# An early-fusion transformer block: weight transposes in the prologue, a bitwise and, five tables of order, a ring of three sums

**Profile.** One profiled execution on the slowest core, in us unless ns is written; L12 is line 12 of the kernel. 1 busy time (PEld: TensorE's weight loads), 2 busy tenths in 40 slices (PEclk: granted clock), 3 DMA queues, 4 the chain that ended last, 5 costly groups with the idle time before them and its releaser, 6 DMA issues.

```text
span 4529.0 us, 78729 instructions
## 1 busy us (share of the span) xinstructions
PE 4423.0 (98%) x26589; PEld 3321.9 (73%) x26589; DVE 3226.5 (71%) x7716; ACT 2289.0 (51%) x5638; POOL 2956.3 (65%) x1806
## 2 busy tenths in 40 slices
PE   6999999999999999999999999999999999999997
PEld 4667777777777777777777777777777777777776
DVE  6568777687776877768687776877768677686755
ACT  2554554455544545545555544555545455455542
POOL 1776666666666666666666666666666666666661
PEclk7999999999999999999999999999999999999998
DMA  2111111111101111111111111111111111111000
GB/s 60 36 40 31 33 38 35 38 29 31 47 26 40 33 33 39 33 33 39 38 29 33 40 33 38 29 32 46 27 40 32 34 39 33 33 39 39 23 22 18
DMA packets 156563, 157.33 MB, mean 35 GB/s; under 512 B 66573, under 2 KB 147972, under 8 KB 156164
## 3 DMA queue, kind: packets, MB, share of 16 engines
q1 hardware_dynamic: 156163, 152.29, 13.4%
HBM read 59.25 MB, written 19.65 MB: 17 GB/s over the span
## 4 chain that ended last, share of the span: by engine, by line
PE 87%; DVE 5%; DMA 2%; ACT 2%; issue 1%; SPq 1%; POOL 1%; ACTq 0%; DVEq 0%; POOLq 0%
PE o_ps L872 24%; PE work L758 13%; PE scores L853 13%; PE scores L855 11%; PE work L824 7%; PE work L808 4%; PE work L785 3%; PE work L749 3%; PE work L742 2%; DVE part_max L1022 2%; DMA k_a<-k_a 2%; DVE h_out L1067 1%; PE work L776 1%; PE work L813 1%; ACT probs L960 1%
## 5 line engine op out<-in xcount | busy, mean ns | idle before, releaser
L1250 POOL TENSOR_TENSOR sums<-sums,probs 128x736 f32<-128x736 f32 (+3 forms) x1344 | 2372.5, 1765 | 692.4 <-ACT probs L960 565.2
L960 ACT ACTIVATE probs<-scores 128x368 f32<-128x368 f32 (+3 forms) x3456 | 1459.4, 475 | 1666.6 <-PE scores L855 1598.0
L1022 DVE TENSOR_REDUCE part_max<-work 128x1 f32<-128x368 f32 (+3 forms) x3456 | 1635.4, 530 | 388.1 <-PE work L758 377.3
L853 PE MATMUL scores<-q_a,k_a 128*128 128x368 f32 (+3 forms) x3456 | 1207.3, 349 | 29.2 <-ACT probs L960 21.9
L872 PE MATMUL o_ps<-probs,values 128*64 128x368 f32 (+1 forms) x6912 | 1151.8, 477 | 0.0
L855 PE MATMUL scores<-q_b,k_b 128*128 128x368 f32 (+3 forms) x3456 | 1142.8, 331 | 0.0
L758 PE MATMUL work<-k_a,q_a 128*128 128x368 f32 (+3 forms) x3456 | 925.1, 353 | 16.8 <-DMA k_a<-k_a 11.7
L872 PEld LDWEIGHTS o_ps<-probs,values 128*64 128x64 f32 (+1 forms) x6912 | 462.2, 136 | 534.4 <-issue 476.3
L853 PEld LDWEIGHTS scores<-q_a,k_a 128*128 128x128 f32 (+1 forms) x3456 | 633.6, 183 | 208.1 <-issue 88.6
L758 PEld LDWEIGHTS work<-k_a,q_a 128*128 128x128 f32 (+1 forms) x3456 | 590.0, 185 | 187.7 <-issue 143.3
L855 PEld LDWEIGHTS scores<-q_b,k_b 128*128 128x128 f32 (+1 forms) x3456 | 636.4, 184 | 13.9 <-issue 3.7
(11 more groups left out here) (185 smaller groups left out, 4415.7 us busy)
## 6 DMA issues: line engine op xcount, KB each, us to landing
sums<-inverse_rows SPq DMA_DIRECT2D x190, 184.0 KB
k_a<-k_a SPq DMA_DIRECT2D x128, 184.0 KB, 2.8
q_b<-q_a SPq DMA_DIRECT2D x128, 184.0 KB, 5.3
k_a<-k_a SPq DMA_DIRECT2D x64, 183.0 KB, 2.7
q_b<-q_a SPq DMA_DIRECT2D x64, 183.0 KB, 7.0
resid_rows<-heads_t SPq DMA_DIRECT2D x16, 576.0 KB, 4.5
h_out<-resid_rows SPq DMA_DIRECT2D x16, 576.0 KB, 8.6
heads_t<-in_pe_table_dram SPq DMA_DIRECT2D x16, 512.0 KB
```

What stands on the lines that cost most here:

```text
L853: nc.tensor.matmul(o, k_a[p % 2][i][:, t * P:t * P + n], q_a[p % 2][i][:, c0:c0 + cw], start=True, stop=False)
L960: nc.scalar.activation(probs[0:n, slot(s), i, 0:cw], scores[0:n, h % SB, 0:cw], ACT.Exp, scale=DH ** -0.5).then_inc(probs_ready, 1)
L1022: nc.vector.tensor_reduce(part_max[0:n, i * IMG + j if j < IMG else 2 * IMG + i, c:c + 1], w[0:n, 0:keys], AX.X, ALU.max).then_inc(drained ...
L1250: nc.gpsimd.tensor_tensor(acc, acc, probs[0:n, slot(s), :, 0:cw], ALU.add).then_inc(sums_done, 1)
```

**Old kernel.**

| | before |
|---|---|
| time, median of 3 runs | 4525.51 us (4525.02 to 4526.53) |
| time of the profiled execution | 4530.92 us |
| its span | 4529.0 us |
| TensorE busy | 4423.0 us (98%) |
| VectorE busy | 3226.5 us (71%) |
| GpSimd busy | 2956.3 us (65%) |
| ScalarE busy | 2289.0 us (51%) |

**Computes.**

```python
segments = jnp.cumsum((t > 39990).astype(jnp.int32), axis=1) % 8      # of the text tokens
h = concat([x @ W_tok + pe, concat([pos, nest[nesting], seg[segments]]) @ W_txt])
y = layernorm(h)
q, k, v = y @ wq[h], y @ wk[h], y @ wv[h]                  # 8 heads of 64
h = h + concat_heads(softmax(q @ k.T / 8) @ v) @ head_kernel
f = layernorm(h) * scale + bias
a, g = split(f @ shared_in_w.T);  out = (silu(a) * g) @ shared_out_w.T + shared_out_b
a, g = split(f @ expert_in_w.T);  he = silu(a) * g
routed = cnt @ expert_out_bias
for e in range(8):                                          # comb: top 2 gates of the chosen group
    routed = routed + comb[:, e:e + 1] * (he @ expert_out_weight[e].T)
h = h + out + routed
```

**Change tried.** The transposes of the FFN weights leave the setup and become seven units "w" of the BEFORE segment; their raw data now lie in buffers that the items use later (the hidden activations and half of the values). The order of the loads changes with them. The low parts of the attention weights are formed between the text additions. A conversion to integers and a bitwise and with 7 replace the chain of compares that took the segment number modulo 8. All five tables are new; the steps of other work follow from the position of their units in the table. The softmax sums have three buffers in place of two, and GpSimd's scaling of an earlier chunk stands at the second step of a chunk. The diff is cut to its core (the tables FIRST and LAST, where sums and maxima also move by some steps, are left out):

```diff
-SUM_AT = 3
-
-PROJ = [4 + j for j in range(NT)]
-STATS, TURN, GATE, WEIGHTS = 13, 18, 22, 25
-EMBED = 59
-MAXROW = 23
-STORE = 102
-INVERT, SCALE_LAST = 2, 8
+SUM_RING = 3
+
...
-/////x/e/e//
-///////f/f/
-f//////v/vvvv/vvvv/
-k/k/k/kmm/kmm/k/mm/mmmm/mm/
-mmm/mmm/mmmm//mmmmm/mmmm/mm/mmm/mmmm/
-mmm/mmmm/mmm/mm/mm/r///
+/x/////ee///
+/www//www////f/f/
+f/w//////vkv/vv/
+kv//kv/mmkm/vkvvmm//m/mkmmm/mm/
+mmm/mmm/mmm//mmmmmm/m/mmmmmm/mmmm/mm/
+mmm/mmmm/mmm/m/mm/mr///
 """.split("/")
...
 EVERY = """
 k/|/k/skmmk/pkmm/pmk|/pmmm/pm/mmpmm/
 |pmmm/mpmmmm/p/mpmsm/mmm/|/mmm/mmmm/mmmm/
 tmm|mm/mtmmm/mmtmm/mmsmm/g/r|vv/vv/vv/k/
-u|c/vk/kuu/uskm/kmum|/mmkum/u/mmm/mum|um/
-mmmum/mmm/um/msmm/mmm/|mmmumm/mmm/mmu/ummm/
-|mmm/mmmum/mmmu/mmsm/muu/|m/vrvuu/uu/uu/
+u|c/vk/kuu/uskm/kumm|/mmkum/u/mmm/mum|um/
+mmmum/mmm/u/mmm/mmm/ms|mmmumm/mmm/mmu/ummm/
+|mmm/mmumm/mmmu/mmm/muu/|sm/vrvuu/uu/uu/
 |uk/ku/uuk/smkm/mkkm/|x/mmem/e/mmm/
-|/mmmum/mmmmu/msm/mmm/mmummm/|mmmmm/mfm/mfuummm/
-|mfm/mmm/mmm/msmm/mmmu/m|r/uv/vvuvuv/vvvuv/
-k|/kuu/uku/ksmm/kmm/|ku/mmu/mmmm/umm/
-|mmm/mmmuu/mmmm/s/mmmmm/m|mmum/umm/mmm/mummm/
-m|mm/mmmmu/mmm/msm/mm/r|///
+|/mmmum/mmmmu/mm/mmm/mmummm/s|mmmmm/mfm/mfuummm/
+|mfm/mmm/mmm/msmm/mmmu/m|r/uv/vvvuv/vvuvvu/
+kk|/u/kuum/kum/kmm/s|ku/mmu/mmmm/um/
+m|mmm/mmmuu/mmmm/s/mmmmm/m|mmum/umm/mmm/mummm/
+m|mm/mmmmu/mmm/msmm/m/r/|//
 """.split("/")
...
 BEYOND = """
-/|//s/p/p/p/p/p/
-p/p/p/p//////
-t/t/t//g/////
-uc//uu/u/u/u/u//uu/
-u//u///u//u/u/
+/|//s/p/p/p/p/pp/
+/p/p/p//////
+t/t/tuug///////
+//uc/uu/u//u//uu/
+uu/////u//u/u/
 /u/u//uu//uu/uu/uu/
-u/u/uu///////
-/u/u///u///uu/
-////u//u/uu/u/
-/uu/uu///u/u//u/
+u/u/u////u///
+//u///u//u/uu/
+/////uu//u/u/
+/uuu/uu///u/u//u/
 /uu////u/u//u/
 /u///////
...
+        "w": [(("weights", g), prep and not attn) for g in range(7)]}
...
+    values = sb(ctx, "values", [P, NT, H * DH])
+    hid = sb(ctx, "hid", [P, 2, KC, GW])
+    out_raw = values[:, :, HALF:2 * HALF]
+    in_raw = hid[:].rearrange("p a k n -> p (a k n)")[:, 0:8 * D].rearrange("p (w a n) -> p w a n", w=2, a=4)
...
-            sp.dma_start(in_raw[:, 0], sh_in.rearrange("(a p) n -> p a n", p=P)).then_inc(raw_loaded, 16)
-            sp.dma_start(in_raw[:, 1], ex_in.rearrange("(a p) n -> p a n", p=P)).then_inc(raw_loaded, 16)
-            sp.dma_start(out_raw[:, 0], sh_out).then_inc(raw_loaded, 16)
-            sp.dma_start(out_raw[:, 1:], ex_out.rearrange("e p n -> p e n")).then_inc(raw_loaded, 16)
-            sp.dma_start(attn_raw[:], attn_w.rearrange("a p n -> p a n")).then_inc(raw_loaded, 16)
+            sp.dma_start(attn_raw[:], attn_w.rearrange("a p n -> p a n")).then_inc(attn_loaded, 16)
+            sp.wait_ge(zeroed, N_ZEROED)
+            for q in range(4):
+                sp.dma_start(tok_blocks[32 * q:32 * q + F, q, :], tok_w).then_inc(raw_loaded, 16)
+            sp.wait_ge(cleared, 1)
+            sp.dma_start(counts[:, 0:IMG, 0:F], x_rows[0]).then_inc(x_loaded, 16)
+            sp.dma_start(h_in[:, 0:IMG, :], pe_rows).then_inc(seeded, 16)
             sp.dma_start(ln_cols[:, 0:1], ln_scale.rearrange("(p a) -> p a", a=1)).then_inc(raw_loaded, 16)
             sp.dma_start(ln_cols[:, 1:2], ln_bias.rearrange("(p a) -> p a", a=1)).then_inc(raw_loaded, 16)
             sp.dma_start(gate_b[:, 0:2], group_b.rearrange("(a n) -> a n", a=1).broadcast_to((P, 2))).then_inc(raw_loaded, 16)
             sp.dma_start(gate_b[:, 2:2 + E], expert_b.rearrange("(a n) -> a n", a=1).broadcast_to((P, E))).then_inc(raw_loaded, 16)
-
-            sp.wait_ge(zeroed, N_ZEROED)
             for q in range(4):
                 sp.dma_start(bias_rows[32 * q:32 * q + E, q, :], ex_out_b).then_inc(raw_loaded, 16)
                 sp.dma_start(bias_rows[32 * q + E:32 * q + E + 1, q, :],
                              sh_out_b.rearrange("(a n) -> a n", a=1)).then_inc(raw_loaded, 16)
-                sp.dma_start(tok_blocks[32 * q:32 * q + F, q, :], tok_w).then_inc(raw_loaded, 16)
-            sp.dma_start(wo[:], head_w.rearrange("(a p) n -> p a n", p=P)).then_inc(raw_loaded, 16)
-            sp.wait_ge(cleared, 1)
-            sp.dma_start(counts[:, 0:IMG, 0:F], x_rows[0]).then_inc(x_loaded, 16)
-            sp.dma_start(h_in[:, 0:IMG, :], pe_rows).then_inc(seeded, 16)
+            sp.dma_start(in_raw[:, 0], sh_in.rearrange("(a p) n -> p a n", p=P)).then_inc(ffn_loaded, 16)
+            sp.dma_start(in_raw[:, 1], ex_in.rearrange("(a p) n -> p a n", p=P)).then_inc(ffn_loaded, 16)
+            sp.dma_start(out_raw[:, 0], sh_out).then_inc(ffn_loaded, 16)
+            sp.dma_start(out_raw[:, 1:], ex_out.rearrange("e p n -> p e n")).then_inc(ffn_loaded, 16)
+            sp.dma_start(wo[:], head_w.rearrange("(a p) n -> p a n", p=P)).then_inc(ffn_loaded, 16)
             sp.wait_ge(s_taken, 11)
             sp.dma_start(text_dram.rearrange("b t d -> t b d"), text_h[:]).then_inc(s_stored, 16)
             sp.wait_ge(s_stored, 16)
-            sp.wait_ge(raw_loaded, 16 * 22)
-
-
-        in_turns = [(in_raw[:, w, a, :], P) for w in range(2) for a in range(4)]
-        out_turns = [(out_raw[:, e, k * P:(k + 1) * P], P) for e in range(1 + E) for k in range(KC)]
-        turns = in_turns + out_turns
-        groups = [turns[n:n + 4] for n in range(0, len(turns), 4)]
-        NG = len(groups)
+            sp.wait_ge(raw_loaded, 16 * 16)
...
-            pe.wait_ge(raw_loaded, 16 * 22)
-            for g, group in enumerate(groups):
-                pe.wait_ge(s_taken, 8 + g)
-                for i, (src, _) in enumerate(group):
-                    last = nc.tensor.transpose(work[:, g % LANES, i * P:(i + 1) * P], src, ident[:])
-                last.then_inc(s_turned, 1)
...
-            act.wait_ge(raw_loaded, 16 * 22)
+            act.wait_ge(attn_loaded, 16)
             v = attn_raw[:].rearrange("p (h w) n -> p w h n", w=3)
             nc.scalar.copy(wqk_hi[:, 0], v[:, 0])
             nc.scalar.copy(wqk_hi[:, 1], v[:, 1])
             nc.scalar.copy(wv_hi[:].rearrange("p (h n) -> p h n", h=H), v[:, 2]).then_inc(s_hi, 1)
...
-            then(nc.vector.tensor_copy(low[:], runs[:]))
-            for m in range(8, TXT + 1, 8):
-                then(nc.vector.tensor_scalar(closes[:], runs[:], float(m), -8.0, ALU.is_ge, ALU.mult))
-                then(nc.vector.tensor_tensor(low[:], low[:], closes[:], ALU.add))
-            nc.vector.tensor_copy(idx[:, 1, :], low[:]).then_inc(s_dve, 1)
+            then(nc.vector.tensor_copy(tok_i[:], runs[:]))
+            then(nc.vector.tensor_scalar(tok_i[:], tok_i[:], 7, None, ALU.bitwise_and))
...
+            dve.wait_ge(s_hi, 1)
+            v = attn_raw[:].rearrange("p (h w) n -> p w h n", w=3)
             for g in range(4):
                 dve.wait_ge(s_turned, 8 + g)
                 nc.vector.tensor_tensor(text_h[:, 4 * g:4 * g + 4, :],
                                         work[0:TXT, g, :].rearrange("p (a b) -> p a b", a=4),
                                         base[:].unsqueeze(1).broadcast_to((TXT, 4, D)), ALU.add).then_inc(s_taken, 1)
...
-            nc.vector.tensor_tensor(wqk_lo[:, 0], v[:, 0], wqk_hi[:, 0], ALU.subtract)
-            nc.vector.tensor_tensor(wqk_lo[:, 1], v[:, 1], wqk_hi[:, 1], ALU.subtract)
-            nc.vector.tensor_tensor(wv_lo[:].rearrange("p (h n) -> p h n", h=H), v[:, 2],
-                                    wv_hi[:].rearrange("p (h n) -> p h n", h=H), ALU.subtract)
+                    nc.vector.tensor_tensor(wqk_lo[:, g], v[:, g], wqk_hi[:, g], ALU.subtract)
+                if g == 2:
+                    nc.vector.tensor_tensor(wv_lo[:].rearrange("p (h n) -> p h n", h=H), v[:, 2],
+                                            wv_hi[:].rearrange("p (h n) -> p h n", h=H), ALU.subtract)
...
-    sums = sb(ctx, "sums", [P, 2, 2, CHUNK])
+    sums = sb(ctx, "sums", [P, SUM_RING, 2, CHUNK])
...
+            elif kind == "weights":
+                if u[1] == 0:
+                    pe.wait_ge(ffn_loaded, 16 * 5)
+                for i, raw in enumerate(weight_groups[u[1]]):
+                    mm = nc.tensor.transpose(w[:, i * P:(i + 1) * P], raw, ident[:])
...
+            elif kind == "weights" and u[1] < 2:
+                nc.scalar.copy(up_hi[:, u[1]].rearrange("p a n -> p (a n)"), w).then_inc(weights_hi, 1)
+            elif kind == "weights":
+                for i in range(len(weight_groups[u[1]])):
+                    m = 4 * (u[1] - 2) + i
+                    e, k2 = m // KC, m % KC
+                    dst = down_sh[:, k2, :] if e == 0 else down_hi[:, k2, (e - 1) * D:e * D]
+                    ins = nc.scalar.copy(dst, w[:, i * P:(i + 1) * P])
+                ins.then_inc(weights_hi, 1)
...
-            if seg.prep and EMBED + 8 <= s <= EMBED + 10:
-                normalise(0, b + 1, h_in, s - EMBED - 8)
+            for g in range(3):
+                if seg.post and s == seg.step["turn2", g] - 2:
+                    normalise(1, b - 1, h_out, g)
+                if seg.prep and s == seg.step["turn1", g] - 3:
```

(169 more changed lines are left out.)

18 lines of the change are left out of this document (removed).

**Effect.** New time over old: 0.9961, so close to no change.

| | before | after |
|---|---|---|
| median of 6 runs each | 4527.19 us (4525.02 to 4528.92) | 4509.09 us (4507.45 to 4511.44) |
| ratio after / before | | 0.9961, 95% interval 0.9948 to 0.9974 |
| span of the profiled execution | 4529.0 us | 4505.6 us |
| TensorE busy | 4423.0 us | 4411.2 us |

The change took 18.1 us (0.39%) off the time. The two profiled executions differ by 23.4 us: that of before was 3.7 us slower than its median (4530.92 against 4527.19), that of after 1.6 us faster than its own. So the profile's stages add up to 5 us more than the medians do.

A forecast was written before the change was run, and what follows sets the result against it. It took TensorE as busy nearly throughout the full items and VectorE's maxima as bounding the rest of the prologue. Setup and prologue 10, full items 4 and tail 3 sum to 17, so 4525.5 becomes about 4508 us, range 4488 to 4528.

The forecast's parts named there:

- the shorter setup: Setup: text path about 4 us earlier, stage ending near 28 instead of 35.4 us, 7 to 8 us gained.
- The prologue's term: Prologue: projections and VectorE's maxima start earlier, 3 to 4 us gained; 10 us together with the setup.
- a charge of 1 us: Prologue: returning transposes take some 5 us on ScalarE and VectorE, mostly during the layer norm's wait; 1 us lost.
- The interleaved projections: Prologue: key and query projections start among the value projections and VectorE's maxima start earlier, 3 to 4 us gained.
- The first failed step: First item: the prediction's sum gave it no term; it counted only setup with prologue, 14 full items and tail.
- the mechanism for the 14 full items: 14 full items: four of twelve sums per item come two or three steps later; 4 us gained, spread 15 either way.
- the ring of three: 14 full items: three sums let nothing pass on GpSimd, as scaling still precedes the next chunk's sums; no separate size.
- The strongest way to the other side: Later inverses delay GpSimd's sums; TensorE stalls 2 us an item, 30 in all, 4538 us; slower by over 0.2%: 0.15.
- The third: Tail: the spread of the last FFN units may give 3 us; no row sized it.

**Why the prediction was right, and where three of its terms were off.**

The measured time, 4509.1 us, is about 1 us from the 4508 that were forecast, and that closeness is luck. The forecast had 10 us for setup and prologue together, 4 for the 14 full items, 3 for the tail and nothing for the first and the last item; the profiles show 10.3, 0.6, 7.9, 3.8 and 0.8. These add up to 23.4 us, and the medians keep 18.1 of them, because the profiled execution of before was slower than its median and that of after faster.

The main cause of the gain is the shorter setup, and its term was right. The forecast took 7 to 8 us for it, from the chain of compares (about 4 us on the path to the text) and from the transposes that stood behind the text. With the setup alone changed, the transposes set into the old prologue and all tables and the ring otherwise as before, the kernel took 4519.88 us against 4526.75, the prologue began at 28.25 us instead of 36.04, and the first chunk was done 7.9 us earlier. The bitwise and alone gave 3.8 us of it.

The prologue's term was right in sum, 3 to 4 us less a charge of 1 us for the transposes that come back there; the trace has 2.5 us to the first scores. Inside it, the charge was not due: with the old order and the seven units of transposes, the normalisation began 10.96 us after the first transpose, as before, since ScalarE and VectorE did nearly all the copies while the statistics and GpSimd's root were under way. The interleaved projections were put at 3 to 4 us and gave 1.5: the first scores came at 86.72 us without them and at 85.22 with them. The other 1.0 us came with the shorter setup and was not forecast: in the old order, too, the same 27 matmuls of the value projections took 4.87 us where they had taken 5.99, at a mean granted clock of 0.67 instead of 0.52. The maxima that followed were 50 in a row at 22.4 us without the new order and 47 at 21.1 us with it, so VectorE's work still filled the stretch, and only a few maxima could go ahead.

The first failed step is the one that gave the first item no gain of its own. With its old table alone put back, the first chunk was done 2.1 us later, and the first item took 212.7 us from first to last chunk instead of 208.5. The old order let the row of maxima of a pair be turned just ahead of the scores that need it. The way through VectorE, SyncE and a transfer of 1.62 us took from 196.46 to 200.14 us; TensorE had 1.9 us of other matmuls for that time and stood idle for the rest. A short stretch at half clock followed (0.57 from 200 to 204 us), which the kernel before does not have there, so against the kernel before the gain is smaller: from the first scores to the first chunk's end 24.4 us became 23.2, and from there to the last chunk 211.1 became 208.5, 3.8 us in all.

The second is the mechanism for the 14 full items, put at 4 us gained with 15 to either side; it was 0.6 in the profiles, and no gain. That the ring of three would let nothing pass on GpSimd was not tested by itself. The longer wait that the later sums bring did come, 755.8 us against 497.9, and the items stayed at 274.6 us. With the old table and two sums the items took 274.42 us, and the kernel 4505.2 us, so the new order gains nothing there and may cost a little; what would cost it is not shown. The gain of 4 us had no row behind it; GpSimd, at 65% busy, had the room, and TensorE, the limit there at 98%, had nothing to win. The strongest way to the other side, a stall of TensorE of 2 us in an item, did not come: its wait for probabilities is 12.2 us where it was 18.6.

The third is the tail, called 3 us without a row to size it; it was 7.9 (94.0 us before, 86.1 after). Up to the root of the variance it saved 3.6. TensorE no longer waits 2.0 us for GpSimd's last sum, and that comes from the last item's table: with its old table alone put back the kernel waited 1.9 us again. The other 1.6 us are TensorE's clock: the 72 matmuls of the output projection take 8.25 us where they took 9.88 at a mean granted clock of 0.83, and with the last item's old table, or with the setup alone changed, they take 8.3 us as well. Behind the root 4.3 us were saved. With the last segment's old table alone put back that part was 3.0 us longer; the new table does FFN matmuls and their copies in the 17 us in which the layer norm and the gate leave TensorE half idle. But with only the first item's table put back, which leaves the tail's order as it is, that part was 1.7 us longer as well, so 1.3 to 3.0 us are the table's, and the rest was not traced to one part.

TensorE's clock had a hand in the short stages. The granted clock of after was 0.56 from 85.0 to 88.5 us and 1.00 from 88.5 to 108.0, that is 1.2 and 2.4 GHz; the kernel before was at 0.55 from 95 to 100 us. The Trainium skill, "TensorE: Matmul & The Clock Gate", section "What's actually happening", says that the throttled state is the default and activity releases it. The trace agrees in the tail's layer norm and gate, where TensorE is busy for 8.5 of 17.1 us: the mean granted clock there is 0.55 before, 0.50 with the last segment's old table alone, 0.67 with the new one. What share of the table's gain the clock has there stays open.

**What to carry to other kernels.**

Work at the start and the end of a kernel is worth nearly its full length where one engine is the limit in between: a setup that ended 7.8 us earlier made the kernel 6.9 us faster, in the profiles 19.4 of 23.4 us came from the first 120 and the last 94 us, and a new order for the 85% in the middle gave no gain. Move one-off preparation into the first stretch where its engines wait for a small serial step, and count in the profile what that stretch has free. When such a change brings several new orders at once, mark common points in both traces and subtract: the stage that gained is seen without a run. For a gain of 1 or 2 us, also compare stages that two traces have in common: the same tail differed by 1.7 us between two executions here.

**What was not expected of the hardware.**

A step of small work on VectorE that had to wait for the one before cost 0.23 to 0.24 us here: an operation on 16x77 elements took 0.19 us, with 0.23 us from start to start in the new chain, so the 20 steps of the old chain took 4.8 us (9.24 to 14.04) and the three of the new one 0.65.

TensorE's clock fell once in the steady part of some executions, near 870 to 890 us, after TensorE had waited 1.6 to 1.9 us for copied keys (in the executions without the fall the same wait was 1.0 to 1.6 us): from 860 to 900 us it was 0.96 in the kernels before and after, and 1.00 with the full items' old table and with the last segment's old table. The item in which it falls took 276.6 to 276.9 us in the four traces that have it and 274.8 to 275.3 in the four that have not, so a profiled execution can be 1 to 2 us off for this alone; it is one reason why stages of single traces should be compared with the items around them.
